# A Mamba layer and a gated FFN on eight cores: FFN adds read PSUM, and one delta*B product in sixteen moves from GpSimd to VectorE

**Profiler page.** One profiled execution on the slowest core, in us unless ns is written; L12 is line 12 of the kernel. 1 busy time (PEld: TensorE's weight loads), 2 busy tenths in 40 slices (PEclk: granted clock), 3 DMA queues, 4 the chain that ended last, 5 costly groups with the idle time before them and its releaser, 6 DMA issues.

```text
span 4133.9 us, 52567 instructions; the slowest of 8 cores (4099.7 to 4133.9 us)
## 1 busy us (share of the span) xinstructions
PE 2721.9 (66%) x11520; PEld 1369.9 (33%) x11520; DVE 3428.5 (83%) x3224; ACT 2492.8 (60%) x4020; POOL 3615.6 (87%) x1615
## 2 busy tenths in 40 slices
PE   3546656676676776776567766767666775756677
PEld 0112213333343243333333233333333333422445
DVE  0488888889998898888998899988998899998931
ACT  1567765676656755676656665576556666566513
POOL 1499999899999999999899999999898999999910
PEclk7657757898778987788877987889877987767879
DMA  8565323121432224222341224222241213211123
GB/s 120 122 88 114 83 63 102 43 84 49 121 78 55 71 61 121 53 66 66 86 106 48 71 59 129 58 69 55 64 126 45 81 51 100 77 30 47 54 92 113
DMA packets 416231, 322.38 MB, mean 78 GB/s; under 512 B 310176, under 2 KB 335140, under 8 KB 407216
## 3 DMA queue, kind: packets, MB, share of 16 engines
q1 hardware_dynamic: 401536, 293.18, 25.7%
q0 software_dynamic: 14384, 25.83, 5.1%
HBM read 318.21 MB, written 42.75 MB: 87 GB/s over the span
## 4 chain that ended last, share of the span: by engine, by line
issue 24%; POOL 24%; DVE 24%; PE 13%; DMA 8%; ACT 6%; SPq 1%; DVEq 1%; POOLq 0%; ACTq 0%
POOL s_hb L1045 17%; DVE s_h L882 17%; PE p_d L445 8%; POOL s_bp L1036 6%; PE p_Y L445 4%; DVE s_bd L863 3%; DMA s_state<-s_h 3%; ACT p_a L619 3%; DMA s_win<-win_bf 2%; DVE s_xm L915 1%; DMA s_B<-xd_row 1%; DVEq L79 1%; PE p_d L516 1%; DVE s_stat L924 1%; ACT L619 1%
## 5 line engine op out<-in xcount | busy, mean ns | idle before, releaser
L1045 POOL TENSOR_TENSOR s_hb<-s_h,s_B 128x1024 fp32r<-128x1024 f32 x1024 | 2401.6, 2364 | 152.1 <-DVE s_h L882 82.7
L619 ACT ACTIVATE p_a<-s_dl,s_A 128x512 f32<-128x512 f32 x2048 | 1392.6, 686 | 901.1 <-DVE s_h L882 898.7
L445 PE MATMUL p_Y<-s_hb,s_identr 128*128 128x512 f32 x2048 | 923.2, 540 | 889.2 <-POOL s_hb L1045 886.5
L882 DVE TENSOR_TENSOR_SCAN s_h<-p_a,s_state,s_bp 128x512 f32<-128x512 f32 x1024 | 1235.4, 1263 | 98.4 <-POOL s_bp L1036 36.8
L1036 POOL TENSOR_TENSOR s_bp<-s_dl,s_B 128x1024 f32<-128x1024 f32 x512 | 1215.0, 2373 | 113.5 <-DMA s_B<-xd_row 108.0
L882 DVE TENSOR_TENSOR_SCAN s_h<-p_a,s_state,s_bd 128x512 f32<-128x512 f32 x1024 | 1238.3, 1263 | 9.3 <-DMA s_state<-s_h 6.9
L445 PEld LDWEIGHTS p_Y<-s_hb,s_identr 128*128 128x128 f32 x2048 | 397.6, 236 | 1298.7 <-issue 1281.6
L863 DVE TENSOR_TENSOR s_bd<-p_dl,s_B 128x1024 f32<-128x1024 f32 x512 | 599.6, 1212 | 150.0 <-ACT p_dl L640 139.3
L445 PE MATMUL p_d<-s_xbf,s_wz 128*128 128x512 bf16 x1024 | 375.3, 479 | 38.5 <-DVE s_xm L902 33.8
L619 ACT ACT_TABLE_LOAD x128 | 164.2, 1283 | 341.0 <-DVE s_h L882 341.0
L445 PE MATMUL p_d<-s_xbf,s_win 128*128 128x512 bf16 x1024 | 286.6, 426 | 64.7 <-DMA s_win<-win_bf 60.2
(11 more groups left out here) (63 smaller groups left out, 2024.3 us busy)
## 6 DMA issues: line engine op xcount, KB each, us to landing
s_win<-win_bf SPq DMA_DIRECT2D x128, 256.0 KB, 4.9
s_wz<-win_bf SPq DMA_DIRECT2D x128, 256.0 KB, 2.8
s_B<-xd_row SPq DMA_DIRECT2D x64, 512.0 KB, 5.7
s_wb<-wout_bf SPq DMA_DIRECT2D x32, 1024.0 KB, 5.2
s_wk<-wk_bf SPq DMA_DIRECT2D x64, 512.0 KB, 4.3
s_wb<-wr_bf SPq DMA_DIRECT2D x32, 1024.0 KB, 5.1
s_cd<-cd_bf SPq DMA_DIRECT2D x128, 128.0 KB, 3.1
s_state<-s_h SPq DMA_DIRECT2D x1024, 1.0 KB, 1.9
```

Of the source, the lines that this page charges most:

```text
L445: return pe.matmul(out, lhsT, rhs, start=first, stop=last, skip_group_check=True)
L619: act.activation(p_a[(g * N + n) % 3][:], s_dl[g % 2][:], AF.Exp, scale=s_A[:, i:i + 1]).then_inc(a_exp, 1)
L882: dve.tensor_tensor_scan(out=h_of(g, p)[:, j, :], data0=p_a[(g * N + n) % 3][:], data1=b_of(g, p)[:, j, :], initial=s_state[:, i:i + 1], o ...
L1045: pool.tensor_tensor(out=s_hb[q % 2][:], in0=h_of(g, p)[:], in1=s_B[p][:], op=OP.mult).then_inc(g_hb, 1)
```

**Old kernel.**

| | before |
|---|---|
| median of 3 runs | 4134.7 us |
| the profiled execution, span of its slowest core (3) | 4133.9 us |
| span of the other cores | 4099.7 to 4120.3 us |
| VectorE busy | 3428.5 us (83%) |
| GpSimd busy | 3615.6 us (87%) |
| ScalarE busy | 2492.8 us (60%) |
| TensorE matmul busy | 2721.9 us (66%) |
| mean granted TensorE clock, core 3 | 0.793 of full speed |

**Reference program.**

```python
# block 1: Mamba, 2048 channels, 16 states
u, z  = split(x @ in_proj.T);  u = silu(causal_conv4(u))
dt, B = split(u @ x_proj.T)              # B: 16 rows
delta = softplus(dt * dt_w + dt_b)
h[t]  = exp(A * delta[t]) * h[t-1] + delta[t] * B[t]   # per channel and state
y[t]  = sum_n h[t, n] * B[t, n]
x1 = layernorm(x + ((y + u * D) * silu(z)) @ out_w.T + out_b)
# block 2: FFN with token shift
xr = mu_r * x1 + (1 - mu_r) * prev(x1);  xk = mu_k * x1 + (1 - mu_k) * prev(x1)
out = layernorm(x1 + sigmoid(xr @ W_r.T) * (relu(xk @ W_k.T)**2 @ W_v.T))
```

**Change tried.**

1. `gated` writes its product back into the PSUM bank of the V product instead of the SBUF tile `s_r`, and signals `v_rv`. `add_x1` reads that bank and x1, and releases the bank. `r_exp` waits for `v_rv`.
2. In odd tiles `g` VectorE makes pairs 0 to 4 of delta*B and GpSimd pairs 5 to 7; in even tiles the split stays four and four. Ring indices and waits follow.
3. `mean_scaled` becomes four `tensor_scalar` of one column each.

```diff
+def dve_pairs(g):
+    return 4 + g % 2
+
+def dve_before(g):
+    return 4 * g + g // 2
...
     def b_of(g, p):
-        return s_bd[p % 2] if p < PD else s_bp[(g * (NP - PD) + p - PD) % 3]
+        if p < dve_pairs(g):
+            return s_bd[p % 2]
+        return s_bp[(g * NP - dve_before(g) + p - dve_pairs(g)) % 3]
...
         def r_exp(c, q, h):
             w.wait_ge(*full("r", c, q, h))
             if c * 8 + 2 * q + h >= 2:
-                w.wait_ge(v_x2, c * 8 + 2 * q + h - 1)
+                w.wait_ge(v_rv, c * 8 + 2 * q + h - 1)
...
         def gated(c, q, h):
             w.wait_ge(*full("v", c, q, h))
             w.wait_ge(a_r, ev(c, 8, 2 * q + h))
-            dve.tensor_tensor(out=s_r[:, h, :], in0=bank("v", c, q, h)[:], in1=s_r[:, h, :],
-                              op=OP.mult).then_inc(read_sem("v", c, q, h), 1)
+            dve.tensor_tensor(out=bank("v", c, q, h)[:], in0=bank("v", c, q, h)[:],
+                              in1=s_r[:, h, :], op=OP.mult).then_inc(v_rv, 1)
 
         def add_x1(c, q, h):
-            w.wait_ge(*readout("v", c, q, h))
+            w.wait_ge(v_rv, ev(c, 8, 2 * q + h))
             w.wait_ge(a_x1, (c + 1) * NT)
-            src = s_r[:, h, :].rearrange("p (a b) -> p a b", a=2)
+            src = bank("v", c, q, h)[:].rearrange("p (a b) -> p a b", a=2)
             dve.tensor_tensor(out=part(q, h), in0=src, in1=part(q, h), op=OP.add
-                              ).then_inc(v_x2, 1)
+                              ).then_inc(read_sem("v", c, q, h), 1)
...
         def mean_scaled(l, c):
             w.wait_ge(a_rstd[l], c + 1)
-            dve.scalar_tensor_tensor(out=s_nmr[:, l, :], in0=s_mv[:, l, :, 0], scalar=-1.0,
-                                     in1=s_rstd[:, l, :], op0=OP.mult, op1=OP.mult
-                                     ).then_inc(v_nmr[l], 1)
+            for tb in range(NT):
+                i = dve.tensor_scalar(out=s_nmr[:, l, tb:tb + 1], in0=s_mv[:, l, tb, 0:1],
+                                      scalar1=s_rstd[:, l, tb:tb + 1], scalar2=-1.0,
+                                      op0=OP.mult, op1=OP.mult)
+            i.then_inc(v_nmr[l], 1)
...
             if on:
+                if dve_pairs(g) == 5:
+                    times_b(g, 4)
                 scans(g, 4)
...
             if live(c):
-                times_b(g, 4)
+                if dve_pairs(g) == 4:
+                    times_b(g, 4)
                 times_h(g, 0)
```

More of the change, by code:

```diff
@@ L22 @@
 NP = N // 2
-PD = 4
 EPS = 1e-5
@@ L226, in build_program @@
     v_nmr = [sem("v_nmr1"), sem("v_nmr2")]
-    v_x2 = sem("v_x2")
+    v_rv = sem("v_rv")
     g_b = sem("g_b")
@@ L258, in b_of, with bd_v, bp_v @@
     def b_of(g, p):
-        return s_bd[p % 2] if p < PD else s_bp[(g * (NP - PD) + p - PD) % 3]
+        if p < dve_pairs(g):
+            return s_bd[p % 2]
+        return s_bp[(g * NP - dve_before(g) + p - dve_pairs(g)) % 3]
+    def bd_v(g, p):
+        return dve_before(g) + p + 1
+    def bp_v(g, p):
+        return g * NP - dve_before(g) + p - dve_pairs(g) + 1
     small = [(a_par, s_A[:]), (dtw_in, s_dtw[:]), (dtb_in, s_dtb[:]),
@@ L625, in delta_exp @@
             if g >= 2:
-                w.wait_ge(g_b, ev(g - 2, NP - PD, NP - PD - 1))
+                w.wait_ge(g_b, bp_v(g - 2, NP - 1))
                 w.wait_ge(a_exp, (g - 1) * N)
@@ L638, in delta_psum @@
             if g:
-                w.wait_ge(v_bd, g * PD)
+                w.wait_ge(v_bd, dve_before(g))
             act.activation(p_dl[:], s_dl[g % 2][:], AF.Copy).then_inc(a_dlp, 1)
@@ L861, in times_b @@
             elif g:
-                w.wait_ge(v_scan, ev(g - 1, N, 2 * (PD - 2 + p) + 1))
+                w.wait_ge(v_scan, ev(g - 1, N, 2 * (dve_pairs(g - 1) - 1 - (dve_pairs(g - 1) - 1 - p) % 2) + 1))
             dve.tensor_tensor(out=b_of(g, p)[:],
@@ L868, in scans @@
             q = g * NP + p
-            if p < PD:
-                w.wait_ge(v_bd, ev(g, PD, p))
+            if p < dve_pairs(g):
+                w.wait_ge(v_bd, bd_v(g, p))
             else:
-                w.wait_ge(g_b, ev(g, NP - PD, p - PD))
+                w.wait_ge(g_b, bp_v(g, p))
             if g >= KE:
@@ L921, in stats @@
             else:
-                w.wait_ge(v_x2, ev(c, 8, 2 * q + h))
+                w.wait_ge(*readout("v", c, q, h))
             for tb in (2 * h, 2 * h + 1):
@@ L1031, in times_b @@
             w.wait_ge(d_B[p], (g // KE + 1) * 16)
-            i = g * (NP - PD) + p - PD
-            if i >= 3:
-                g3, p3 = (i - 3) // (NP - PD), (i - 3) % (NP - PD) + PD
+            g3, p3 = (g, p - 3) if p - 3 >= dve_pairs(g) else (g - 1, NP - 3 + p - dve_pairs(g))
+            if g3 >= 0:
                 w.wait_ge(v_scan, ev(g3, N, 2 * p3 + 1))
```

**Predicted.** It took GpSimd as the limit in slots without FFN adds and VectorE in those with them. 75 + 45 - 15 = 105 us less gave 4030 us, shaded to 4040, range 3980 to 4125.

**After the run.** Run time went down by 2.9%.

The kernel takes 4010.4 us (median of 4 runs, 4000.5 to 4031.2) against 4127.5 us for the kernel before, measured beside it: ratio 0.9705, 95% interval 0.9663 to 0.9747, or 117 us less. The profiled execution took 4000.5 us, its slowest core (7) has a span of 3999.0 us, the others 3976.9 to 3998.1.

A forecast was written before the change was run, and what follows sets the result against it.

The forecast's parts named there:

- The FFN stretches: Slots with FFN adds: unblocked adds relieve VectorE of 118 us, fifth products take 17 back, GpSimd catches up some; 75 us gained.
- The slots without FFN adds: Roughly 65 slots limited by GpSimd: moving one product per two slots gains 0.7 us a slot, 45 us in all.
- Residual-add slots: Slots with residual adds: VectorE is nearly full, so the extra product may cost 15 us.
- The other side: V bank held one slot longer: TensorE waits 6 us in 27 slots, 160 us lost, 4190 us; slower 0.09.
- the shading: Whole kernel: the summed forecast of 4030 us was moved to 4040 us.

**Why the prediction was right, and which terms were off.**

**Main cause.** The FFN adds had both inputs in SBUF and stood blocked behind GpSimd. With their first input in PSUM all 64 take 0.66 to 0.69 us instead of up to 11.1. This alone took the kernel from 4127.5 to 4044.9 us; moving the products alone took it to 4063.0; both together to 4010.4. What the moved products gave is 42 us in slots 7 to 12, where GpSimd was full, and some in the first chunk. Giving the finished kernel's add two SBUF inputs again, with order, semaphores and split kept, cost 47 us. The Trainium skill has a rule on this under "SBUF — State Buffer", "Who interferes with whom": a VectorE instruction with two SBUF inputs contends with a GpSimd instruction that reads SBUF, one with at most one SBUF input, outside the two-port modes, does not. The traces agree, 2.506 against 0.674 us in the mean; they also show an add shut out for 11.10 us, through the rest of one GpSimd instruction of 2.4 us and four more behind it.

**The FFN stretches, 75 us predicted: right in size, with one wrong reason.** The prediction took 118 us of blocked time off VectorE, gave 17 us back for fifth products (those moved to VectorE in odd tiles) and left some 26 for GpSimd's catching up, a figure that it did not work out. On the slowest cores the total time of the 64 adds fell by 160.4 - 43.2 = 117 us, in the median of the cores by 103 (98 to 120). The gate runs once per slot; by the intervals between gates, in the median of the cores, the PSUM operand alone shortened these stretches by 85 us, so 18 us of the blocked time bought nothing; the whole change shortened them by 68, so the moved products took 17 us back. But the prediction held VectorE to be the limit there, from its 30.00 of 30 us busy. Part of that was the block. With the PSUM operand alone GpSimd is busy for 30.00 of 30 us in such a stretch, VectorE for 27.73 to 29.89. The two are near balance, so there the fifth product makes VectorE the slower one in odd tiles: the two intervals that hold one took 27.9 and 29.3 us with the PSUM operand alone and 29.2 and 30.2 with the whole change.

**The slots without FFN adds, 45 us predicted: right in sum, partly by luck.** The prediction took 0.7 us from each of about 65 slots, since it feared that VectorE's room would cap the gain. In slots 7 to 12 it was 1.2 us a slot (42 us over 35 intervals), all that half a product is worth; the first chunk gave 10 us over 16 slots. A rate that was too low and a count that was too high cancelled. VectorE did not cap the gain: intervals of 25.8 and 27.9 us in the mean alternate, in step with eleven and twelve GpSimd instructions, and the longer ones still contain a wait of the gate for the last state sum (2.81 us in one of them). But the room is used up: in one of the short intervals, of 25.5 us, VectorE is idle for no more than 0.31 us.

**Residual-add slots, 15 us of loss predicted: the step that was wrong.** The prediction held VectorE to be nearly full in the slots with residual adds, which lie in slots 1 to 7, so that an extra product would cost time. No loss shows: with the whole change these slots took 1237.3 us against 1241.2 in the median of the cores, a difference smaller than that between cores of one kernel; with the products moved alone they took 1249.3, with the PSUM operand alone 1245.6. The premise failed: in the kernel before VectorE is idle for 20 to 22 us of the 177 us of these six intervals in each chunk, most of it before a gate that waits for the last state sum, and in the kernel after for 16 to 19. Of the three intervals that hold a fifth product two became 0.4 and 0.3 us longer (27.6 to 28.0 and 29.3 to 29.6), not 1.2, and the third 0.6 shorter (29.6 to 29.0).

**The other side.** The prediction's strongest way to a slower kernel was TensorE waiting for the V bank, held one slot longer, with 160 us and 4190 us in all. (By its own terms, with the odd slots gaining nothing, that case comes to 4220 us or more.) The query for the add's line in the kernel after shows who waited for it, us and times:

```profile
who waited for it (us, times):
  PE p_d L462: 5.7, 7
```

5.7 us in the whole kernel: the release comes early enough.

**Sum.** Predicted 105 us less, shaded to 4040; measured 117 us less, 4010. The stages, by the intervals between gates, gave 68 us where 75 were counted, 52 where 45 were, and 4 where 15 of loss were charged: 124 in the profiled executions. The miss is the residual slots and the shading. The parts alone gain 83 and 65 us, 148 together, 31 more than both: the moved products alone had already taken 42 of the 103 us of blocked time that the PSUM operand removes, and once it is removed the fifth product costs 17 us in the FFN stretches. The four small `tensor_scalar` of `mean_scaled` were not run alone; its instructions took 16.7 us before and 9.1 after, so 7.6 us of VectorE's time are at stake in it. The finished kernel with two SBUF inputs in the add took 4057.0 us, the kernel with the products moved alone 4063.0. These two differ in `mean_scaled`, in the order of releases and in what the add reads from SBUF; the 6 us between them lie within the spread of the measurements.

**What to carry to other kernels.**

Look for single long durations among short ones of the same VectorE instruction, and lay the other engine's timeline beside them: a longest of 11.1 us over a median of 0.83 is a block. Another place for one operand removed it whole; less work on the other engine only shortened it, from 103 to 61 us. Busy time that contains a block does not tell which engine will set the pace without it; here VectorE looked full, and once the block was gone GpSimd was the limit. When work is then shared out between two engines, do it by stage: one product moved per two slots paid 1.2 us a slot where GpSimd alone was full and cost 17 us in the stretches where the two were balanced. And before a difference of some us in one stage is explained, look at how far the cores of one kernel differ there: in slots 1 to 7 it was up to 19 us.

**What the hardware showed that was not expected.**

A blocked VectorE add can be passed over by several GpSimd instructions that follow each other without a gap: on the kernel before's slowest core 10 of 64 adds took 7.7 to 11.1 us, through the whole run, and each ended 0.54 to 0.56 us after the run's last instruction. It is no rule: 18 others got in after 1.6 to 2.9 us, ahead of a GpSimd instruction that then took 2.80 instead of about 2.36 us. Nothing here shows what decides between the two. The other way round the price is small: a GpSimd instruction that began 0.28 us behind such an add took 2.60 us; in the kernel after, where the add reads PSUM, GpSimd instructions that began during one took 2.35 to 2.38.

A small instruction is not safe either. The scaling of the means reads two SBUF inputs of only 4 columns. Of its 16 instructions in the kernel before the shortest took 0.16 us, the median 0.40, and one 7.9 us, nearly half of the 16.7 us of them all; with the PSUM operand alone, where this instruction is as before, the longest took 7.4 us. As four instructions with one tensor input of one column each it took 0.21 us each, none over 0.22: 0.8 us together, more than the median before, but without the block.
